# Query projection folded into the value matmuls of a graph attention kernel

## The edit

From map index 2 on (the third map) the queries come out of the value matmuls: the weight matrices `w_hi` and `w_lo` get 32 more columns, so each matmul has 288 columns. A bank then holds one block, `turn_ps` two, and a map is copied out in four pairs (`copy_pair`) instead of two halves. The query columns arrive with nodes on the partitions; VectorE transposes them in 32×32 squares, rounds and subtracts them on 128 partitions × 256 (`turn_queries`), and SyncE writes both parts to a DRAM scratch and reads them back in six transfers as three groups of 32 rows. The nodes then stand in the order (position in block, block), so the score matmuls take their weights with a step of 8 elements, and exp reads the scores with a step of 8 and writes them in the old order. The value matmuls of a map run a step earlier, in slots 5, 6, 7 and the next 0, so `vt` has three slots and `x` is split one step earlier.

```diff
-        w_hi = sb("w_hi", [P, 2 * C], F32R)
-        w_lo = sb("w_lo", [P, 2 * C], F32R)
+        w_hi = sb("w_hi", [P, WW], F32R)
+        w_lo = sb("w_lo", [P, WW], F32R)
...
-        qa = sb("qa", [REP, 2, N], F32R)
-        qb = sb("qb", [REP, 2, N], F32R)
+        queries = sb("queries", [REP, 2, 2, N], F32R)
+        q_turned = sb("q_turned", [P, SQ, NB])
+        q_parts = sb("q_parts", [P, 2, NB * SQ], F32R)
...
+            def save_queries(b):
+
+                sp.wait_ge(q_lo_done, b - PROJECTED + 1)
+                if b >= PROJECTED + 2:
+
+                    sp.wait_ge(queries_loaded[b % 2], 16 * QUERY_READS * ((b - PROJECTED) // 2))
+                sp.dma_start(q_shuffle[b % 2].rearrange("j p h f -> (j p) (h f)"),
+                             q_parts[:, :, :].rearrange("p h f -> p (h f)").bitcast(F32)).then_inc(queries_saved, 16)
+
+            def load_queries(b):
+
+                sp.wait_ge(queries_saved, 16 * (b - PROJECTED + 1))
+                sp.wait_ge(scores_done, NB * (b - 1))
+                for r, side, part in ((0, 0, 0), (0, 1, 0), (2 * D, 1, 0), (D, 0, 0), (D, 1, 1), (2 * D, 0, 1)):
+                    sp.dma_start(queries[r:r + D, b % 2, side, :].rearrange("p (j f) -> p j f", j=QUADS).bitcast(F32),
+                                 q_shuffle[b % 2, :, :, part, :].rearrange("j p f -> p j f")
+                                 ).then_inc(queries_loaded[b % 2], 16)
...
+            save_queries(PROJECTED)
+            load_queries(PROJECTED)
             for b in range(LAST):
                 if b < SHUFFLED:
                     save_squares(b)
                 if b >= 1 and b - 1 + XSLOTS < B:
                     load_next(b - 1)
+                if b + 3 < B:
+                    save_queries(b + 3)
                 if b < SHUFFLED:
                     load_shuffled(b)
+                if b + 3 < B:
+                    load_queries(b + 3)
                 if b >= 1:
                     store(b - 1)
...
             for s in range(1, LAST):
-                add_bias(s + 1, 0)
                 scale_values(s, 2)
                 if s + 2 < B:
-                    split_x(s + 2)
-                add_bias(s + 1, 1)
+                    add_bias(s + 2, 0)
+                if s + 3 < B:
+                    split_x(s + 3)
                 if s >= 2:
                     root(s - 2)
                 scale_values(s + 1, 0)
+                if s + 2 < B:
+                    add_bias(s + 2, 1)
                 add_residual(s - 1)
                 scale_values(s + 1, 1)
...
+            def copy_pair(b, i):
+
+                if b >= 3:
+
+                    free = [g for g, (lo, hi) in enumerate(OUT_GROUPS) if hi >= 2 * i + 2][0]
+                    act.wait_ge(pre_done, NO * (b - 3) + free + 1)
+                act.wait_ge(vt_done, copies_to(b, 2 * i + 2))
+                act.copy(vt[:, b % 3, 2 * i:2 * i + 2, :],
+                         turn_ps[:, :].rearrange("p (n w) -> p n w", n=2)[:, :, 0:WW]).then_inc(vt_copied, 1)
 
             def exponent(b, k):
...
                 act.wait_ge(max_done, NB * b + k + 1)
-                act.activation(probs[:, p, k, :], score_ps[:, k % 2, :], ACT.Exp, bias=neg_max[:, p, k:k + 1],
+                to, score = probs[:, p, k, :], score_ps[:, k % 2, :]
+                if b >= PROJECTED:
+
+                    to = to.rearrange("p (k n) -> p k n", k=NB)
+                    score = score.rearrange("p (n k) -> p k n", k=NB)
+                act.activation(to, score, ACT.Exp, bias=neg_max[:, p, k:k + 1],
                                accum_out=row_sum[:, p, k:k + 1]).then_inc(exp_done, 1)
...
             for s in range(1, LAST):
-                if s + 2 < B:
-                    round_x(s + 2)
-                copy_vt(s + 1, 0)
                 for k in range(NB):
                     exponent(s + 1, k)
-                    if k == 1:
-                        copy_vt(s + 1, 1)
-                    if k == 3 and s + 2 < B:
-                        round_q(s + 2)
+                    if s == 1 and k == 0:
+                        copy_pair(3, 2)
+                    if s == 1 and k == 1:
+                        copy_pair(3, 3)
+                    if s >= 2 and k == 0 and s + 2 < B:
+                        copy_pair(s + 2, 3)
+                    if s + 3 < B:
+                        if k == 3:
+                            round_x(s + 3)
+                        if k >= 5:
+                            copy_pair(s + 3, k - 5)
                     if k == 6:
                         relu(s - 1)
...
+            def turn_queries(b):
+
+                done = b - PROJECTED + 1
+                dve.wait_ge(vt_copied, copies_to(b, NB))
+                dve.transpose(q_turned[:, :, :].rearrange("p a k -> p k a"), vt[:, b % 3, :, 2 * C:WW]).then_inc(q_turn_done, 1)
+                if b >= PROJECTED + 1:
+
+                    dve.wait_ge(queries_saved, 16 * (done - 1))
+                dve.wait_ge(q_turn_done, done)
+                whole = q_turned[:, :, :].rearrange("p a k -> p (a k)")
+                dve.tensor_copy(q_parts[:, 0, :], whole).then_inc(q_hi_done, 1)
+                dve.wait_ge(q_hi_done, done)
+                dve.tensor_tensor(q_parts[:, 1, :], whole, q_parts[:, 0, :].bitcast(F32),
+                                  ALU.subtract).then_inc(q_lo_done, 1)
...
                 if t == 14:
-                    split_q(2, 0)
-                    split_q(2, 1)
+                    turn_queries(2)
...
                     row_max(s + 1, k)
                     if k == 0:
                         row_recip(s, 2)
+                    if k == (2 if s == 1 else 1) and s + 2 < B:
+                        turn_queries(s + 2)
...
                     if k == 4:
                         combine(s, 0)
-                        if s + 2 < B:
-                            split_q(s + 2, 0)
-                    if k == 5 and s + 2 < B:
-                        split_q(s + 2, 1)
...
-                if k == 0:
+                if k == 0 and b < PROJECTED:
                     pe.wait_ge(q_split, 4 * b + (3 if b == 0 else 4))
+                if k == 0 and b >= PROJECTED:
+                    pe.wait_ge(queries_loaded[b % 2], 16 * QUERY_READS * ((b - PROJECTED) // 2 + 1))
...
+                rows = q_side(b, 0)[:, k * P:(k + 1) * P]
+                if b >= PROJECTED:
+
+                    rows = q_side(b, 0).rearrange("p (n k) -> p n k", k=NB)[:, :, k]
                 for cols in HALVES:
-                    done = pe.matmul(score_ps[:, k % 2, cols], qa[:, b % 2, k * P:(k + 1) * P], qb[:, b % 2, cols],
+                    done = pe.matmul(score_ps[:, k % 2, cols], rows, q_side(b, 1)[:, cols],
                                      start=True, stop=True)
...
+            def values_adj_queries(b, i):
+
+                pe.wait_ge(vt_copied, copies_before(b) + i)
+                if i == 0:
+                    pe.wait_ge(x_lo_done, b)
+                    if b == PROJECTED:
+                        pe.wait_ge(wq_parts_done, 2)
+                for c in range(2):
+                    rows = slice((2 * i + c) * P, (2 * i + c + 1) * P)
+                    o = turn_ps[:, c * BANK:c * BANK + WW]
                     pe.matmul(o, x_hi[:, b % 2, rows], w_hi[:, :], start=True, stop=False)
                     pe.matmul(o, x_hi[:, b % 2, rows], w_lo[:, :], start=False, stop=False)
                     done = pe.matmul(o, x_lo[:, b % 2, rows], w_hi[:, :], start=False, stop=True)
...
-                if t == 13:
-                    project(2)
+                if t >= 10 and t <= 13:
+                    values_adj_queries(2, t - 10)
                 if t == 14:
                     attend_first_rest(0)
                     attend_first_rest(1)
                     attend_first_rest(2)
                 if t == 15:
                     attend_first_rest(3)
+                if t >= 14:
+                    values_adj_queries(3, t - 14)
             for s in range(1, LAST):
                 for k in range(NB):
                     scores(s + 1, k)
-                    if k == 4 and s + 2 < B:
-                        project(s + 2)
                     attend(s, k)
-                    if k < 2:
-                        values_and_adj(s + 1, k)
+                    if s == 1 and k < 2:
+                        values_adj_queries(3, k + 2)
+                    if s >= 2 and k == 0 and s + 2 < B:
+                        values_adj_queries(s + 2, 3)
+                    if k >= 5 and s + 3 < B:
+                        values_adj_queries(s + 3, k - 5)
```

More of the change, by code:

```diff
@@ L44, with attention_kernel @@
 BV, BT, GAMMA, BETA, MEAN, VAR = range(6)
-def attention_kernel(nc, x, adj, wq_rep, vectors, shuffle, out):
+def attention_kernel(nc, x, adj, wq_rep, vectors, shuffle, q_shuffle, out):
     B, C, N = x.shape
@@ L62, in attention_kernel @@
     SHUFFLED = LAST - 1
+    PROJECTED = 2
+    WW = 2 * C + D
+    PAIRS = NB // 2
+    QUERY_READS = 6
```

(87 more changed lines are left out.)

## The computation

```python
x_q = jnp.einsum('dc,bcn->bnd', wq, x)          # wq is 32 x 128
x_k = jnp.einsum('dc,bcn->bdn', wq, x)          # the same numbers, turned
energy = jnp.einsum('bnd,bdm->bnm', x_q, x_k)   # 1024 x 1024
attn = jax.nn.softmax(energy, axis=-1)
attn = attn / (EPS + attn.sum(axis=1, keepdims=True))
x_v = jnp.einsum('dc,bcn->bdn', wv, x) + bv[None, :, None]
x_r = jnp.einsum('bdn,bnm->bdm', x_v, attn)
t = jnp.einsum('dc,bcn->bdn', wt, x - x_r) + bt[None, :, None]
t = batch_norm(t)
return layer_norm(x + x + relu(t))
```

## Baseline

| | |
|---|---|
| time, median of 3 runs | 388.08 us (387.73 to 388.61) |
| span of the profiled execution, slowest core | 387.1 us |
| other cores | 384.4 to 386.6 us |
| TensorE matmuls busy | 372.6 us (96%) |
| VectorE busy | 301.2 us (78%) |
| ScalarE busy | 248.7 us (64%) |
| GpSimd busy | 159.7 us (41%) |
| chain of waits that ended last | TensorE 87%, VectorE 6%, issue 3%, ScalarE 1%, DMA 1% |
| one step in the middle of the kernel, 163.66 to 186.20 us | 22.54 us: TensorE 22.40, VectorE 18.53, ScalarE 15.22, GpSimd 9.86 us busy |

### Profiler output for the unedited kernel

The page is one execution under the profiler, slowest core; times in us unless marked ns, Lnnn a source line. Parts: engine busy times, 40 slices in busy tenths (PEclk is TensorE's granted clock), DMA queues, the critical chain, the costliest instruction groups (busy, mean ns, idle before and its releaser), DMA issues.

```text
span 387.1 us, 8229 instructions; the slowest of 8 cores (384.4 to 387.1 us)
## 1 busy us (share of the span) xinstructions
PE 372.6 (96%) x2831; PEld 349.2 (90%) x2831; DVE 301.2 (78%) x553; ACT 248.7 (64%) x364; POOL 159.7 (41%) x141
## 2 busy tenths in 40 slices
PE   6899999999999999999999999999999999999992
PEld 5689899999999999999999999999999999999991
DVE  2676876969787896978789697878969787896755
ACT  4587765766757677675767767576776757665411
POOL 1244242361717246271724627172452617243342
PEclk9799999999999999999999999999999999999998
DMA  7300020131505124150512315051241503021112
GB/s 173 110 3 0 2 83 28 59 108 54 165 0 183 38 97 122 54 165 3 186 32 102 119 53 165 2 189 31 104 115 56 164 1 137 28 110 56 56 56 108
DMA packets 15448, 32.10 MB, mean 83 GB/s; under 512 B 1968, under 2 KB 9264, under 8 KB 15408
## 3 DMA queue, kind: packets, MB, share of 16 engines
q1 hardware_dynamic: 15264, 31.32, 24.9%
q10 hardware_dynamic: 144, 0.26, 0.2%
HBM read 15.85 MB, written 15.73 MB: 82 GB/s over the span
## 4 chain that ended last, share of the span: by engine, by line
PE 87%; DVE 6%; issue 3%; ACT 1%; DMA 1%; DVEq 0%; SPq 0%; POOL 0%; POOLq 0%; ACTq 0%
PE att_ps L752 54%; PE score_ps L726 15%; PE turn_ps L741 4%; PE turn_ps L743 4%; PE turn_ps L742 4%; DVE neg_max L485 2%; PE turn_ps L694 2%; PE turn_ps L696 2%; PE turn_ps L695 2%; ACT probs L389 1%; DMA x_sb<-x 1%; DVE pre L533 1%; PE score_ps L715 1%; DVE qa L480 0%; DVE y_sb L565 0%
## 5 line engine op out<-in xcount | busy, mean ns | idle before, releaser
L752 PEld LDWEIGHTS att_ps<-values,probs 128*128 128x128 f32 x2048 | 247.8, 191 | 11.3 <-issue 0.3
L752 PE MATMUL att_ps<-values,probs 128*128 128x129 f32 x2048 | 249.0, 274 | 0.2 <-POOL values L297 0.2
L389 ACT ACTIVATE probs<-score_ps,neg_max 128x1024 f32<-128x1024 f32 x128 | 142.8, 1116 | 92.9 <-DVE neg_max L485 92.9
L485 DVE TENSOR_REDUCE neg_max<-score_ps 128x1 f32<-128x1024 f32 x128 | 155.1, 1213 | 34.4 <-PE score_ps L726 33.5
L726 PE MATMUL score_ps<-qb,qa 96*128 96x512 f32 x256 | 88.0, 426 | 2.0 <-DVE qb L480 1.1
L304 POOL TENSOR_TENSOR y_sb<-y_sb,x_sb 128x1024 f32<-128x1024 f32 x15 | 35.8, 2384 | 123.9 <-ACT y_sb L399 123.3
L281 POOL TENSOR_TENSOR vt<-vt,value_bias 128x512 f32<-128x512 f32 x32 | 41.0, 1281 | 32.6 <-ACT vt L379 32.6
L726 PEld LDWEIGHTS score_ps<-qb,qa 96*128 96x128 f32 x256 | 39.3, 191 | 5.2 <-issue 4.3
L297 POOL TENSOR_TENSOR values<-vt,values 128x256 f32<-128x256 f32 (+1 forms) x45 | 34.2, 761 | 20.6 <-DVE values L514 20.6
L533 DVE SCALAR_TENSOR_TENSOR pre<-att_ps,col_inv,vt 128x128 f32<-128x128 f32 x128 | 37.6, 345 | 6.5 <-DVE col_inv L524 2.9
L741 PE MATMUL turn_ps<-w_hi,x_hi 128*128 128x256 f32 x128 | 39.3, 307 | 1.7 <-DVE w_lo L498 1.5
(11 more groups left out here) (70 smaller groups left out, 239.4 us busy)
## 6 DMA issues: line engine op xcount, KB each, us to landing
x_sb<-x SPq DMA_DIRECT2D x15, 512.0 KB, 4.0
out<-y_sb SPq DMA_DIRECT2D x15, 512.0 KB, 2.6
shuffle<-squares SPq DMA_DIRECT2D x14, 512.0 KB, 2.9
shuffled<-shuffle SPq DMA_DIRECT2D x56, 128.0 KB, 3.0
x_sb<-x SPq DMA_DIRECT2D x2, 256.0 KB, 3.7
out<-y_sb SPq DMA_DIRECT2D x1, 256.0 KB, 2.0
out<-y_sb ACTq DMA_DIRECT2D x1, 256.0 KB, 2.4
adj_sb<-adj SPq DMA_DIRECT2D x1, 64.0 KB, 4.2
```

Of the source, the lines that this page charges most:

```text
L389: act.activation(probs[:, p, k, :], score_ps[:, k % 2, :], ACT.Exp, bias=neg_max[:, p, k:k + 1], accum_out=row_sum[:, p, k:k + 1]).then_in ...
L485: dve.tensor_reduce(neg_max[:, b % 2, k:k + 1], score_ps[:, k % 2, :], AX.X, ALU.max, negate=True).then_inc(max_done, 1)
L752: done = pe.matmul(att_ps[:, (b * NO + g) % 2, at:at + VW], probs[:, b % 2, i, j * P:(j + 1) * P], values[:, b % 2, i, :], start=(i == 0 a ...
```

## On the chip

The kernel now needs 2.3% more time.

The changed kernel takes 396.92 us (median of 4 runs, 396.19 to 398.61), against 388.1 us before: the ratio is 1.0228, 95% interval 1.0202 to 1.0254. It is slower by 8.8 us, and the forecast of 379 us with its range of 372 to 391 us missed. The profiled execution spans 394.5 us on its slowest core.

The account below looks back on a forecast made before the run. The prediction took TensorE, busy 96% of the span, as the bound: 388.1 − 15.1 (its own work) + 4 (third map's queries) + 2 (low part of x) = 379.0 us, range 372 to 391 us.

Parts of the forecast that it names:

- The wait for the third map's queries: At the start: turn, split and two transfers take 7 to 8 us against about 4 us of TensorE work, +4 us.
- The weight load: Score matmuls, weights at a step of 8 elements: taken at the present 191 ns, which no row proves; no added time.
- its rival: Score matmuls: strided weight loads not hidden, 0.1 us more for each of 16 a map, 401 us; slower had chance 0.21.
- The low part of x: Twelve maps: it starts after the fourth exp, ends about when TensorE wants it in slot 5; +2 us allowed.
- The sum of TensorE's own work: From the third map on: projection matmuls −1.40 us, wider value matmuls +0.32 us, net −1.08 us a map, −15.1 us over 14.
- the round trip through DRAM: Steady state: a whole map passes before the queries are wanted, so about 5.9 us of transfers are hidden.
- exp, which now reads PSUM with a step of 8: ScalarE's exp on the scores: taken at its present 1116 ns, which no row proves; no added time.

## Looking back

### Why the prediction was wrong

In this part a pipeline step is the time of one map (22 us), and a step of 8 or 2 is the distance of the elements that a weight load reads.

The change saved TensorE the time that it was meant to: with the losses below taken out the kernel took 374.37 us against 388.5 us, 14.1 us less. Two losses of like size ate more than that. The larger, and the main cause, lies in the middle maps: the weight loads of the score matmuls, now at a step of 8 elements, became slower (the step of 8 alone, put into the kernel before, cost 13.7 us), and behind them lay hidden that the low part of the next x comes late; with both taken out the kernel fell from 387.32 to 374.37 us, 13.0 us. The other is one wait at the start with the low clock behind it: without it the changed kernel took 387.32 instead of 396.92 us, 9.6 us. It took both to make the change slower: with the wait gone the kernel is level with the one before (ratio 0.9970), and with only the losses of the middle maps gone it would take about 374.4 + 9.6 = 384 us, an estimate, as that kernel was not run. Of the 17.9 us between the forecast of 379 and the measured 396.9 us, about 11 lie in the middle maps, where the prediction had allowed 2, and 5.6 in the wait, where it had allowed 4; the rest is 1 us of TensorE's sum and 0.4 us of the reference.

- **The wait for the third map's queries was mis-sized.** The prediction put +4 us on it: turn and split 1.1 us (an estimate), a store of 2.9 us and loads of 3.0 us and a little more, against 4 us of TensorE work. Without the transfers of the third map the kernel took 387.32 instead of 396.92 us: the price is 9.6 us. The 4 us of TensorE work were right (47.60 to 51.64 us). But from the start of the turn until TensorE went on, 11.2 us passed and not 7 to 8: turn and split took 2.1 us, the store 2.1 us, and the read back 6.8 us, because it is six transfers from one queue, whose issue alone took 2.70 us. So TensorE stood still for 7.1 us. And the standstill changed the clock, which the prediction put at nothing: in the 8 us behind it the granted clock was 0.66, at first 0.50, its lower level of 1.2 GHz, and 16 attention products took 3.29 instead of 1.70 us; this was worth about 2.7 us.
- **The weight load was taken at its old 191 ns,** so the sum had nothing for it. By this step of the prediction the gain of the middle maps vanished. With a step of 8 elements (32 bytes) the load took 314 ns on average (329 ns in the middle), and a pair of score matmuls 0.69 instead of 0.545 us. Added alone to the kernel before, the step of 8 cost 13.7 us (402.43 us). The prediction had named this as its rival, at 0.1 us for each load; it is 0.07 us, and over 16 loads a map that about equals the 1.08 us that the missing projection should bring. That the rival's 401 us lies near the measured 396.9 us is partly luck: it counted 22 us for the loads, more than they cost, and too little for the wait. With a step of 2 elements the load took 199 ns. This agrees with the Trainium skill, Advanced Engine Details and Errata, section Memory Cachelines: SBUF is read in lines of 16 bytes, and an access pattern needs at least two hits on a line for full speed; a step of 2 floats has two, a step of 8 has one. A step of 4, which would tell this rule from another, was not run.
- **The low part of x had about the size that was allowed, but by luck.** The prediction allowed +2 us for its later start. In the changed kernel it costs about 1.2 us: in each middle pipeline step the value matmuls start 0.15 us after the low part is done, but at 22.25 us a pipeline step this is almost the moment at which TensorE, held up by its slow weight loads, gets there anyway. In the kernel that the prediction had in mind, with fast weight loads, the term is mis-sized. With the weights taken from neighbouring columns again the low part sets the pipeline step at 21.97 us, so that this repair brought only 4.3 us (392.63 us), or 4.8 us without the wait at the start (387.32 to 382.56 us). With x rounded one exp earlier as well, the kernel took 374.37 us: 8.2 us less. Two limits lay close together, and removing one uncovers the other.
- **The sum of TensorE's own work came out nearly right, partly by luck.** The prediction removed 1.40 us and added 0.32 us a map, −15.1 us in all. With the losses out of the way the value matmuls had grown by 0.45 us a map (four groups of six at 0.87 us, where there had been two groups of twelve at 1.51 us), and two of the eight score pairs had become about 0.08 us shorter each. The kernel took 374.37 us against 388.5 us: −14.1 us. Its pipeline step had become 1.24 us shorter, not 1.08 (22.52 to 21.28 us), because a gap of about 0.25 us in most pipeline steps of the kernel before, which the prediction did not count, had for the greater part gone too.
- **In the steady state the round trip through DRAM is hidden,** as forecast: TensorE waited for queries from DRAM once, at the start. And exp, which now reads PSUM with a step of 8, took no longer: 1114 ns against 1116, as the prediction had assumed without a row to prove it.

The sum, from the kernel in which all three are removed back to the changed one: 388.5 − 14.1 = 374.4; late rounding +8.2 = 382.6; step of 8 +4.8 = 387.3; third map's transfers +9.6 = 396.9 us. The order matters for the middle two, which hide each other: with x rounded early the step of 8 should cost about 22.25 − 21.3 = 0.95 us a pipeline step, some 11 us over twelve, an estimate from the two step lengths, as that kernel was not run.

### What to carry to other kernels

When a change turns a layout around, price the reads of every later consumer at its new step, the weight loads of matmuls first: here a step of 32 bytes in SBUF ate nearly all that 84 removed matmuls gave in the middle maps (22.5 us a pipeline step before, 22.25 us after). A round trip that a pipeline hides in the middle stands open in its first iteration; count it there from the first instruction that makes the data to the last landing, and add what an idle TensorE loses in clock afterwards. And where repairing a cause gives back less than its own size, look for the wait that has appeared in its place before calling the theory wrong.

### What the runs showed of the hardware

- A weight load of 96 × 128 float32r from SBUF took 190 ns with neighbouring columns, 199 ns with a step of 2 and 329 ns with a step of 8; of the last, about 0.07 us a load was not hidden behind the matmuls.
- ScalarE's read of PSUM with a step of 8 float32 was as fast as the contiguous one (1114 and 1116 ns for 1024 columns).
- After 7.1 us without matmuls TensorE's granted clock was 0.50, its lower level, for another 4.4 us of work, and a 129-column product took 0.206 us (3.29 / 16) instead of 0.106.
